# Second attention: the stacks of the third and fourth head group are issued by GpSimd instead of SyncE

**Profiler page.** One profiled execution on the slowest core, in us unless ns is written; L12 is line 12 of the kernel. 1 busy time (PEld: TensorE's weight loads), 2 busy tenths in 40 slices (PEclk: granted clock), 3 DMA queues, 4 the chain that ended last, 5 costly groups with the idle time before them and its releaser, 6 DMA issues. The chain is left out here.

```text
span 565.8 us, 11257 instructions; the slowest of 8 cores (558.1 to 565.8 us)
## 1 busy us (share of the span) xinstructions
PE 443.4 (78%) x4604; PEld 222.2 (39%) x4604; DVE 411.3 (73%) x738; ACT 281.4 (50%) x361; POOL 127.3 (23%) x168
## 2 busy tenths in 40 slices
PE   3695778779368899999999999973637767769997
PEld 2252323323134444444444444442324434335544
DVE  6338898888578988889888855535885996357655
ACT  3232545645349776687766753134554568112110
POOL 3601322666300000000000000136098844000000
PEclk9998579979869999999999999989756788969999
DMA  7932000005001101111100111015344232000000
GB/s 228 285 77 78 30 1 4 2 2 83 0 1 40 39 8 34 38 39 39 24 18 1 57 58 34 24 39 193 128 162 141 83 133 76 2 0 1 1 19 19
DMA packets 29155, 31.70 MB, mean 56 GB/s; under 512 B 12848, under 2 KB 18608, under 8 KB 28848
## 3 DMA queue, kind: packets, MB, share of 16 engines
q1 hardware_dynamic: 28096, 30.30, 18.2%
q10 hardware_dynamic: 1008, 0.69, 0.5%
HBM read 26.63 MB, written 0.52 MB: 48 GB/s over the span
## 5 line engine op out<-in xcount | busy, mean ns | idle before, releaser
L1160 ACT ACTIVATE nf_sign<-nf_vn,nf_offset 128x1536 f16<-128x1536 f32 x70 | 107.0, 1567 | 2.1 <-PEq L509 2.0
L647 ACT ACTIVATE a_PT<-score 128x1024 f32<-128x1024 f32 (+2 forms) x80 | 64.6, 810 | 76.8 <-PE score L839 48.6
L673 DVE TENSOR_REDUCE a_Mx<-score 128x2 f32<-128x256 f32 (+2 forms) x96 | 79.6, 859 | 23.0 <-PE score L811 22.4
L1150 DVE TENSOR_SCALAR nf_over<-nf_vn 128x1536 f16<-128x1536 f32 x80 | 75.9, 949 | 0.0
L839 PE MATMUL score<-a_Qst,a_Kst 50*128 50x128 f16 (+5 forms) x256 | 33.6, 306 | 44.5 <-DMA a_Qst<-a_msp 21.7
L279 POOL TENSOR_TENSOR f_n_rstd<-f_n_ve,mhalf 128x1 f32<-128x1 f32 x8 | 5.1, 642 | 219.6 <-DVE f_n_ve L274 219.6
L1183 PE MATMUL score<-nf_over,nf_diag 64*64 64x512 f16 x320 | 32.1, 392 | 25.0 <-DVE nf_dq L1287 11.4
L1183 PE MATMUL score<-nf_sign,nf_diag 64*64 64x512 f16 x480 | 45.6, 392 | 0.0
L825 PE MATMUL score<-a_Kst,a_Qst 48*128 48x128 f16 (+2 forms) x192 | 34.5, 366 | 13.2 <-DMA a_Qst<-a_qs 8.8
L855 PE MATMUL turn<-a_PT,a_V 128*32 128x128 f32 (+5 forms) x512 | 42.4, 446 | 1.4 <-DVE a_msp L683 1.2
L560 POOL TENSOR_SCALAR_AFFINE_SELECT a_PT<-a_PT 128x256 f32<-128x256 f32 x64 | 30.1, 488 | 53.1 <-ACT a_PT L647 52.7
(11 more groups left out here) (233 smaller groups left out, 1059.6 us busy)
## 6 DMA issues: line engine op xcount, KB each, us to landing
nf_raw<-in_w SPq DMA_DIRECT2D x22, 256.0 KB, 3.9
dq_unit<-in_w SPq DMA_DIRECT2D x5, 1024.0 KB, 7.9
nf_w<-in_w SPq DMA_DIRECT2D x1, 2816.0 KB, 19.3
w_raw<-in_wqkv SPq DMA_DIRECT2D x4, 512.0 KB, 9.2
xres<-in_w SPq DMA_DIRECT2D x2, 1024.0 KB, 6.0
ao<-in_w SPq DMA_DIRECT2D x2, 1024.0 KB, 7.1
nf_vn<-in_wqkv SPq DMA_DIRECT2D x4, 384.0 KB, 3.6
a_Qst<-a_qs SPq DMA_DIRECT2D x21, 64.0 KB, 2.6
```

The lines of the kernel that those rows point to most:

```text
L647: act.activation(PT[hh][:, :, chunk_at[c]:chunk_at[c] + chunk_n[c]], score[pair_of["T", s, hh, c]][:, :, 0:chunk_n[c]], ACT.Exp, scale=sca ...
L673: dve.tensor_reduce(Mx[:, u, :, e, qt], score[pair_of["S", g, hh, t]][:, :, s_at[qt]:s_at[qt] + KEYS * (qt + 1)], AX.X, ALU.max).then_inc( ...
L1150: dve.tensor_scalar(over[place % len(over)], unit.vn[i % 2][:, :], NF4_BOUNDS[k], first, ALU.is_le if k < ZERO else ALU.is_gt, ALU.mult).t ...
L1160: act.activation(signs[made % len(signs)], unit.vn[i % 2][:, :], ACT.Sign, scale=SIGN_LINES[n][0], bias=self.offset[:, n:n + 1]).then_inc( ...
```

**Starting point.**

- time, median of 2 runs: 573.1 us (568.95 to 577.25)
- profiled execution, its own time: 568.82 us
- its span, slowest core (core 2): 565.8 us, all cores 558.1 to 565.8
- mean granted TensorE clock, core 2: 0.897
- busy in the span: PE / DVE / ACT / POOL: 443.4 / 411.3 / 281.4 / 127.3 us
- second attention, its scores: 397 to 484 us of the span
- 397 to 411 us: PE / DVE / ACT / POOL busy: 9.02 / 12.91 / 8.21 / 0.83 of 14.00 us
- 411 to 433 us: PE / DVE / ACT / POOL busy: 10.65 / 14.77 / 10.37 / 22.00 of 22.00 us

**Reference program.**

```python
# second attention, 32 query heads of 16, 8 key heads, rotary embedding, causal
x = x + _L1_attn_ref(_layernorm(x, axis=-1), L1_attn_Wq, L1_attn_Wk, L1_attn_Wv, L1_attn_Wo)
...
q = _rope(q, THETA)
k = _rope(k, THETA)
scores = jnp.einsum('bkgqd,bkmd->bkgqm', qg, k) / np.sqrt(HEAD_DIM)
scores = jnp.where(causal, scores, -jnp.inf)
attn = jax.nn.softmax(scores, axis=-1)
out = jnp.einsum('bkgqm,bkmd->bkgqd', attn, v)
return out @ Wo
...
# second feed-forward block: its weights are scaled per block of 128 x 128
wdq = (wq.reshape(N // BS, BS, K // BS, BS) * w_scale[:, None, :, None]).reshape(N, K)
```

**Modification.** In the attention with rotary embedding (the second) the twelve DMAs that stack the queries of groups 2 and 3 are issued by GpSimd: six right after `low(2)`, six right after `low(3)`, both ahead of the scaling of units 3 and 4. They count on semaphores of their own, and TensorE waits for those. SyncE goes from the stacks of group 1 and two unit loads straight to `rows(0, 0)`, then to the two next unit loads and `rows(0, 1)`. The first attention is unchanged.

```diff
--- before.py
+++ after.py
@@ -426,6 +426,8 @@
                         "qe", "ke", "qsw_d", "ksw_d", "qrot", "krot")]
                 s_stack = [[both(f"a_stack{f}{i}") for i in range(NG)] for f in range(2)]
                 s_rows = [both(f"a_rows{u}") for u in range(2)]
+                by_pool = () if rope is None else (2, 3)
+                s_stack_pool = {g: sem(n_(f"stack_pool{g}")) for g in by_pool}
 
                 side.borrow([w[:, :, :].rearrange("p h n -> p (h n)") for w in (*Qst[0:NG - 1], Kst[0])] if NKG > 1 else [],
                             s_st, (NG - 1) * HH * NCH)
@@ -501,10 +503,14 @@
 
                                 for a in range(2):
                                     e.dma_start(to[:, 2 * a:2 * a + 2, :], ks[g][a * 64 + f:(a + 1) * 64:2, k, :]).then_inc(s_stack[f][g], 16)
+                    stack_q(e, g, f, s_stack[f][g])
+
+                def stack_q(e, g, f, s_done):
+
                     e.wait_ge(s_qd, g + 1)
                     for r, k in enumerate(Q_TERMS):
                         e.dma_start(Qst[g][64 * f + r * HD:64 * f + (r + 1) * HD, :, :],
-                                    qs[g][f * 64:(f + 1) * 64, k, :]).then_inc(s_stack[f][g], 16)
+                                    qs[g][f * 64:(f + 1) * 64, k, :]).then_inc(s_done, 16)
 
                 with nc.Block() as block:
                     @block.sync
@@ -525,14 +531,14 @@
                         stack(sp, 1, 1)
                         side.sync(sp, -2)
                         for s in range(-1, NG):
-                            if s < 0:
+                            if s < 0 and not by_pool:
                                 stack(sp, 2, 0)
                                 stack(sp, 2, 1)
                             if s >= 0:
                                 rows(s, 1)
                             if s + 1 < NG:
                                 rows(s + 1, 0)
-                            if s < 0:
+                            if s < 0 and not by_pool:
                                 stack(sp, 3, 0)
                                 stack(sp, 3, 1)
                             side.sync(sp, s)
@@ -562,8 +568,11 @@
                             ins.then_inc(s_sel, 1)
 
                         side.pool(pool, -2)
-                        low(2)
-                        low(3)
+                        for g in (2, 3):
+                            low(g)
+                            if g in by_pool:
+                                for f in range(2):
+                                    stack_q(pool, g, f, s_stack_pool[g])
                         side.pool(pool, -1)
                         for s in range(NG):
                             if select_p:
@@ -815,8 +824,11 @@
                         def scores(g, hh, t):
 
                             if hh == 0 and t == 0:
-                                for f in range(2):
-                                    pe.wait_ge(s_stack[f][g ], stacked(g))
+                                if g in by_pool:
+                                    pe.wait_ge(s_stack_pool[g], 16 * 2 * len(Q_TERMS))
+                                else:
+                                    for f in range(2):
+                                        pe.wait_ge(s_stack[f][g ], stacked(g))
                             to = turn(("S", g, hh, t))
                             for qt in qsets[t]:
                                 N = KEYS * (qt + 1)
```

**Outcome.** Slower: a run takes 1.9% more time than it did.

The changed kernel takes 582.99 us (median of 11 runs, 577.07 to 591.6) against 572.1 us for the kernel before (median of 10, 567.82 to 577.25). The ratio is 1.0187, 95% interval 1.0127 to 1.0247: slower by nearly 2%, clear of noise, though whether by more than 2% is not settled. In every kernel here some executions have a few cores at a lower mean granted clock (about 0.87 instead of 0.90), which take 8 to 10 us longer and then set the time; the cores at the higher clock have a median span of 573.8 us in the executions of the changed kernel, against 562.5 and 564.0 us in the two sets of executions of the kernel before that were timed beside the experiments.

What follows compares the result with a forecast made beforehand. ScalarE's wait for GpSimd's delayed scaling was to absorb nearly all row-wait gains: 1.5 us gained to 4.5 lost, plus about 1 us through VectorE, so about 2 us slower than a run between 569 and 577: 574 us, range 566 to 582.

Steps and rivals of the forecast that it cites:

- "Slower": Whole kernel: about 2 us slower than before; chance 0.08 of slower by over 2%, 0.88 within 2%.
- what GpSimd's DMAs add: Second attention: twelve issues on GpSimd ahead of its scaling make ScalarE wait; between 1.5 us gained and 4.5 us lost.
- issue time: GpSimd ahead of scaling: about 3.8 us for six DMAs, by SyncE's 3.82, or at slowest 1.1 us an issue.
- a later start of the scaling: GpSimd's scaling, which started at 411.46 us before, starts 4 us late, or 9.5 us late with the slowest issues.
- The wait put down to it: ScalarE waits for GpSimd's scaling: unit 4 comes at 425 to 430.5 us instead of 421, holding the third pair of heads.
- the one for VectorE: VectorE's low parts and maxima stand behind the same pieces of ScalarE: about 1 us lost for that chain.
- The step on the first wait: TensorE's first wait for rows, 6.13 us until 414.48: rows leave SyncE about 2.8 us earlier without six stack DMAs ahead.
- The second wait: TensorE's second wait for rows, 7.36 us until 427.48, could shrink by more than 2.8 us, some 4 us at best.

**Why the prediction had the sign right and the size wrong.**

The forecast was about 2 us slower, 574 us with a range of 566 to 582 and 0.88 on "within 2%". Measured: 582.99 against 572.1 us, ratio 1.0187, about 10.7 us slower, just outside the range. "Slower" came out, but not by the way that was argued. (The forecast added 2 us to a kernel "between 569 and 577", whose middle is 573; that gives 575 and not 574, and changes nothing.)

**The main cause.** A two-input operation of VectorE on SBUF (the low part of a weight unit, `scalar_tensor_tensor`) was locked out by GpSimd's unbroken run of scaling for 15.94 us, on all eight cores (the run is twenty instructions of 128 x 512, about 1.0 us each, called rows here); before, the same operations took at most 2.01 us. TensorE waited 15.68 us for the maximum behind it. What brings it about is that GpSimd has issued a DMA right ahead of that run.

- With one of the twelve stack DMAs on GpSimd and the others on SyncE, behind its next unit loads, the lock-out is there (21.11 us, 582.76 against 570.81 us). With all twelve on SyncE, so without that DMA and the 0.30 us that GpSimd waits ahead of it, it is away (no such operation over 2.08 us, 572.84 against 575.51 us).
- With all twelve on GpSimd and VectorE's operation moved 0.33 us deeper into a row it stays (15.60 us, 585.11 against 575.51 us). So it does not hang on the moment within a row.
- With all twelve and one wait of 1.17 us inside the scaling it is away, and nearly all of the loss with it (at most 2.06 us, 572.01 against 570.81 us).
- With no DMA on GpSimd, but its scaling delayed by a wait so that VectorE comes at the same moment as in the changed kernel, it is away too (1.95 us, 575.87 against 575.51 us); as a wait alone would do that, this run only agrees.

**The step that failed: what GpSimd's DMAs add.** The prediction counted only issue time and a later start of the scaling, and let VectorE suffer by "about 1 us". The issue time was about right: 3.02 us for six DMAs, the scaling about 3.4 us later against its low part (413.58 - 409.58 = 4.00 us, before 411.46 - 410.84 = 0.62). The wait put down to it was small: ScalarE idled 1.13 and 0.81 us for GpSimd and began on the second weight unit of the run (unit 4) at 421.63, where 425 to 430.5 had been forecast, as the rows now followed each other undelayed. The term that was mis-sized is the one for VectorE: about 1 us in the forecast, 15.94 us for one operation in the trace. The lock-out was in no term.

**How the two engines share SBUF.** In the kernel before they take turns: VectorE's operation, which takes 1.20 to 1.22 us unhindered, takes at most 2.01 us, so it waits for less than one row of 1.0 us. In the changed kernel VectorE lost to fifteen rows in succession. A reduction of one SBUF tile took 0.42 us in the midst of such a run, the two-input operation behind it 15.60 us. The Trainium skill, "SBUF — State Buffer", section "Who interferes with whom", says that VectorE and GpSimd share a port pair as an exclusive lock, that a VectorE instruction with two SBUF inputs contends with a GpSimd instruction that reads SBUF, and that one with at most one SBUF input, outside VectorE's two-port modes, does not. The traces agree with which instruction is hit. The same section has the lock held "for the whole instruction", and the loser blocked meanwhile. The kernel before agrees; the changed kernel does not, as its VectorE was blocked for fifteen instructions and not for one. The measurement decides.

**The step on the first wait.** The prediction took 2.8 us off TensorE's first wait for the rows of the maxima, as six stack DMAs stood ahead of them on SyncE. The rows did leave about 2.8 us earlier, right when the maxima were ready, but the wait was 4.73 to 6.95 us against 5.99 to 6.38 before: TensorE could start 4.4 us after the last issue (409.33 to 413.78) where it had been 1.1 us (413.41 to 414.48). The DMA engines were 0.96 busy from 406.75 to 409.4 us and 0.83 from 411.0 to 413.6: two loads of 1 MB had gone out some 4 us ahead of the rows, and GpSimd's stack DMAs went out beside them. With SyncE issuing the stacks behind the next loads, and none by GpSimd, the same two loads stand ahead and the wait was 3.28 to 5.18 us. The means over the eight cores are 6.09 us before, 4.10 us so, and 5.93 us in the changed kernel: by these single profiles the stack DMAs in flight from GpSimd took back about 1.8 of the 2.0 us gained.

**The second wait.** That TensorE's second wait for rows of the maxima could shrink too was right in kind: in the same kernel, with no DMA on GpSimd, its mean over the eight cores fell from 6.83 to 5.54 us, 1.3 us where some 4 us had been named as possible. Together both waits are worth 0.55% there (572.84 against 575.51 us). With all twelve DMAs on GpSimd and a wait of 1.17 us inside its scaling, which removes the lock-out, nothing clear was left of the gain (572.01 against 570.81 us): ScalarE then idles 4.04 us for unit 4.

**What stays open.** Why GpSimd, once it has issued a DMA, does not let VectorE in between two rows, until it has waited once, is not shown by any trace. Nor is how short a wait suffices; 1.17 us is the shortest that was tried. One combination was not run: neither a DMA nor a wait ahead of GpSimd's scaling, and VectorE coming for the first time some 5 us into it. Without either, VectorE came 0.5 us in and again later, and got through each time.

**What to carry to other kernels.**

Before a DMA is moved to GpSimd, look at what GpSimd does right behind it: an unbroken run of arithmetic there can lock two-input operations of VectorE out until it ends (15.94 and 21.11 us here), though the DMA itself costs only 0.5 to 0.7 us. Leave such DMAs to SyncE, or let GpSimd wait for something once, before the run or early in it; with a pause of 5.84 us before the run the kernel was still 0.9% slower, with one of 1.17 us inside it not clearly so; and suspect this when one VectorE instruction in a timeline lasts exactly until GpSimd goes idle. And an issue order is not a landing order: rows that left 2.8 us earlier gained next to nothing while other DMAs kept the DMA engines busy.

**What the runs showed of the hardware that was not expected.**

- With no DMA ahead, the two engines alternate: GpSimd's row of 1.0 us becomes up to 2.02 us and VectorE's operation of 1.2 us up to 2.01 us. With a DMA right ahead, GpSimd's rows follow each other at 1.00 us (12.01 us for twelve, 15.43 before), and VectorE's two-input operation lasts 15.94 us.
- One DMA of 32 KB is enough, and one wait of 1.17 us ends it for the rest of the run.
- The operation that one DMA held up had begun 0.56 us ahead of GpSimd's first row, so beginning first, by its record, did not save it. The issuing by itself holds nothing up: in the changed kernel a two-input operation that began at 410.70, while GpSimd issued six DMAs from 410.54 on, and ended ahead of the scaling took 0.68 us.
- While locked out, the instruction counts as busy: VectorE showed 14.87 of 14.90 us busy with one instruction, so its busy time rose (422.3 us in the page of the profile after, 411.3 before) with the same 738 instructions.
- The granted clock of TensorE was 0.50, the lower of its two levels (1.2 of 2.4 GHz), through the whole stall, in which it was busy for 0.78 of 14.90 us; it was 0.50 too from 411 to 433 us in the kernel before.
